# Causal attention with values as the stationary operand, alternating 64-row score tiles and router weights loaded over partitions

### What does this kernel compute?

```python
rw = _gating(hidden_states, sim_matrix, gates)                      # [token, 16]
q = jnp.einsum('bte,bted->btd', rw, jnp.einsum('btc,ecd->bted', hidden_states, q_proj))
# k and v alike, from k_proj and v_proj
scores = jnp.einsum('bqd,bkd->bqk', q, k) * scale
scores = jnp.where(causal, scores, -jnp.inf)
attn = jnp.einsum('bqk,bkd->bqd', jax.nn.softmax(scores, axis=-1), v)
mixed = attn[:, :, None, :] * rw[..., None]                         # [token, 16, 64]
return jnp.einsum('bted,edc->btc', mixed, o_proj)                   # added to x
```

### Which lines change?

`expert_front` turns `rw` with one more transpose for each chunk, and stores it by expert. `causal_attention` takes the 32 query tiles of both sequences in one unrolled order, with buffers for both. Each score chunk of 512 keys uses 64 rows of the array, even chunks the lower and odd chunks the upper half; `q` is loaded to both halves. The product with `v` has `v`, doubled to 128 columns, as the stationary operand and the turned probabilities as the moving one, so the result is turned already; VectorE multiplies it with `rwB`, the router weights of a tile, which DMA lays out over the partitions (512 KB for each tile, four buffers). The eight transposes of `mixed` go, and the division by the softmax sum moves to the addition to `x`. The moves of the probabilities alternate between ScalarE and VectorE.

```diff
+                def move_rw(c):
+                    act.wait_ge(rw_psum, c + 1)
+                    at_least(act, rw_out, c * 16)
+                    nc.scalar.activation(rwT[:], pX[0:TPC * NE, D:D + 128], ACT.Copy).then_inc(rwT_ready, 1)
...
+                def turn_rw(c):
+                    pe.wait_ge(rw_ready, c + 1)
+                    nc.tensor.transpose(pX[0:TPC * NE, D:D + 128], rw[:, c % 2, :, :].rearrange("p j e -> p (j e)"), ident[:]).then_inc(rw_psum, 1)
...
-                    products(c, 0, 0, PAIRS)
+                    products(c, 0, 0, PAIRS // 2)
+                    turn_rw(c)
+                    products(c, 0, PAIRS // 2, PAIRS)
...
-        qT, kT = s.sb("qT", [HD, L]), s.sb("kT", [HD, L])
-        v, rw, x = s.sb("v", [128, QT, HD]), s.sb("rw", [128, QT, NE]), s.sb("x", [128, QT, D])
+        qT, kT = s.sb("qT", [128, B, L]), s.sb("kT", [128, B, L // 2])
+        v, x = s.sb("v", [128, B, QT, 2, HD]), s.sb("x", [128, B, QT, D])
+        rwB = s.sb("rwB", [128, NRW, KO, TILE])
         probs = s.sb("probs", [128, 2, L])
-        probsT = s.sb("probsT", [128, 2, CH])
-        smax, nmax, ssum, rsum = (s.sb(n, [128, QT]) for n in ("smax", "nmax", "ssum", "rsum"))
-        attn, mixed = s.sb("attn", [128, 2, HD]), s.sb("mixed", [128, 2, NE, HD])
-        mixedT = s.sb("mixedT", [128, KO, TILE])
+        probsT = s.sb("probsT", [128, 4, CH])
+        smax, nmax, ssum, rsum = (s.sb(n, [128, UNITS]) for n in ("smax", "nmax", "ssum", "rsum"))
+        mixedT = s.sb("mixedT", [128, 2, KO, TILE])
...
+                    k_src = a["qkT"][HD:2 * HD, b * L:(b + 1) * L].rearrange("p (c h t) -> p h c t", h=2, t=CH)
+                    for h in range(2):
+                        sp.dma_start(qT[h * HD:(h + 1) * HD, b, :], a["qkT"][0:HD, b * L:(b + 1) * L]).then_inc(qk_in[b], 16)
+                        sp.dma_start(kT[h * HD:(h + 1) * HD, b, :].rearrange("p (c t) -> p c t", t=CH), k_src[:, h, :, :]).then_inc(qk_in[b], 16)
...
+                    for h in range(2):
+                        sp.dma_start(v[:, b, :, h, :], v_view[:, b * QT:(b + 1) * QT, :]).then_inc(v_in[b], 16)
...
+                def load_rw(u):
+                    at_least(sp, mix_ready, u - NRW + 1)
+                    src = a["rwT"][u * NE:(u + 1) * NE, :].rearrange("(g h) t -> h g t", h=2)
+                    for h in range(2):
+                        sp.dma_start(rwB[h * HD:(h + 1) * HD, u % NRW, :, :], src[h:h + 1, :, :].broadcast_to([HD, KO, TILE])).then_inc(rw_in[u % NRW], 16)
...
-                with sp.Fori(0, B - 1) as b:
-                    sp.wait_ge(s_psum, (b + 1) * QT)
-                    load_qk(b + 1)
-                    sp.wait_ge(attn_psum, (b + 1) * QT)
-                    load_v(b + 1)
-                    sp.wait_ge(mix_ready, (b + 1) * QT)
-                    load_rw(b + 1)
-                    store_x(b)
-                    sp.wait_ge(x_out, (b + 1) * 16 * QUARTERS)
-                    load_x(b + 1)
-                store_x(B - 1)
+                load_rw(2)
+                load_rw(3)
+                load_qk(1)
+                load_v(1)
+                load_x(1)
...
+                def move(u, g):
+
+                    n = FIRST[u] + g
+                    w = min(GRP, u % QT + 1 - g * GRP) * 128
+                    dve.wait_ge(pT_psum, n + 1)
+                    at_least(dve, attn_psum, n - 3)
+                    nc.vector.tensor_copy(probsT[:, n % 4, 0:w], pT[:, n % 2, 0:w]).then_inc(dve_moved, 1)
...
+                def spread(u):
+
+                    dve.wait_ge(rw_in[u % NRW], (u // NRW + 1) * 32)
+                    dve.wait_ge(attn_psum, FIRST[u + 1])
+                    at_least(dve, o_psum, u - 1)
+                    nc.vector.tensor_tensor(mixedT[:, u % 2, :, :], pA[:, 0:TILE].unsqueeze(1).broadcast_to([128, KO, TILE]), rwB[:, u % NRW, :, :], ALU.mult).then_inc(mix_ready, 1)
...
+                peak(0)
+                for u in range(UNITS):
+                    if u + 1 < UNITS:
+                        peak(u + 1)
+                    for g in range(GROUPS[u]):
+                        if not by_act(g):
+                            move(u, g)
+                    dve.wait_ge(exp_done, u + 1)
+                    spread(u)
+                    if u:
+                        add(u - 1)
+                add(UNITS - 1)
...
+                exponent(0)
+                for u in range(UNITS):
+                    for g in range(GROUPS[u]):
+                        if by_act(g):
+                            move(u, g)
+                    if u + 1 < UNITS:
+                        exponent(u + 1)
...
-                    def mixed_transposes(t):
-                        pe.wait_ge(mix_ready, b * QT + t + 1)
-                        src = mixed[:, t % 2, :, :].rearrange("p e d -> p (e d)")
-                        for hlf in range(2):
-                            bank_free("m", 2 * t + hlf)
-                            for i in range(4):
-                                m = 4 * hlf + i
-                                last = nc.tensor.transpose(pT[:, bank("m", 2 * t + hlf), i * 128:(i + 1) * 128], src[:, m * 128:(m + 1) * 128], ident[:])
-                            last.then_inc(mT_psum, 1)
...
-                            last = nc.tensor.matmul(pA[:, 0:HD], probsT[:, bank("p", n), i * 128:(i + 1) * 128], v[:, kt, :], start=(kt == 0), stop=(kt == t))
...
+                    for kc in range(GROUPS[u]):
+                        k0, w, h = kc * CH, min(CH, n - kc * CH), kc % 2 * HD
+                        last = nc.tensor.matmul(pS[:, k0:k0 + w], qT[h:h + HD, b, qt * 128:(qt + 1) * 128], kT[h:h + HD, b, kc // 2 * CH:kc // 2 * CH + w], start=True, stop=True)
...
+                        last = nc.tensor.matmul(pA[:, 0:TILE], v[:, b, kt, :, :].rearrange("p h d -> p (h d)"), probsT[:, n % 4, i * 128:(i + 1) * 128], start=(kt == 0), stop=(kt == qt))
+                    last.then_inc(attn_psum, 1)
...
+                scores(0)
+                pe.wait_ge(ident_in, 16)
+                for u in range(UNITS):
+                    if u + 1 < UNITS:
+                        scores(u + 1)
+                    turn(u, 0)
+                    for g in range(1, GROUPS[u]):
+                        turn(u, g)
+                        attend(u, g - 1)
+                    attend(u, GROUPS[u] - 1)
+                    if u:
+                        outputs(u - 1)
+                outputs(UNITS - 1)
```

More of the change, by code:

```diff
@@ L678, in expert_front @@
         qkT = s.sb("qkT", [128, CH])
+        rwT = s.sb("rwT", [TPC * NE, 128])
         NP = 4
@@ L687, in expert_front @@
         x1_out, qk_out = s.sem("x1_out"), s.sem("qk_out")
-        rw_out, v_out = ([s.sem(f"{n}_{par}") for par in ("even", "odd")] for n in ("rw_out", "v_out"))
+        rw_psum, rwT_ready, rw_out = s.sem("rw_psum"), s.sem("rwT_ready"), s.sem("rw_out")
+        v_out = [s.sem(f"v_out_{par}") for par in ("even", "odd")]
         const_set, simsq_ready, sim_psum, eps_ready, pow_sim, sim_ready, sig_ready = (s.sem(n) for n in (
@@ L697, in expert_front @@
         yT_view = a["yT"].rearrange("(m p) t -> p m t", p=128)
-        xr_view, x1_view, rw_view, v_view = (a[n].rearrange("(n p) d -> p n d", p=128) for n in ("xr", "x1", "rw", "v0"))
+        xr_view, x1_view, v_view = (a[n].rearrange("(n p) d -> p n d", p=128) for n in ("xr", "x1", "v0"))
         PAIRS = NE // 2
@@ L717, in store_rw @@
                 def store_rw(c):
-                    sp.wait_ge(rw_ready, c + 1)
-                    sp.dma_start(rw_view[:, c * TPC:(c + 1) * TPC, :], rw[:, c % 2, :, :]).then_inc(rw_out[c % 2], 16)
+                    sp.wait_ge(rwT_ready, c + 1)
+                    sp.dma_start(a["rwT"][c * TPC * NE:(c + 1) * TPC * NE, :], rwT[:]).then_inc(rw_out, 16)
                 def store_v(c):
@@ L739, in _ @@
                 load_y(1)
-                store_rw(0)
                 for c in range(NCH):
+                    store_rw(c)
                     if c:
@@ L748, in _ @@
                     store_v(c)
-                    if c + 1 < NCH:
-                        store_rw(c + 1)
                 store_qk(NCH - 1)
-                for sem in (x1_out, qk_out):
+                for sem in (x1_out, qk_out, rw_out):
                     sp.wait_ge(sem, 16 * NCH)
-                for sem in (*rw_out, *v_out):
+                for sem in v_out:
                     sp.wait_ge(sem, 16 * NCH // 2)
@@ L854, in gate_b @@
                     ch.step(nc.vector.reciprocal(total[:], total[:]))
-                    at_least(dve, rw_out[c % 2], c // 2 * 16)
+                    at_least(dve, rw_psum, c - 1)
                     nc.vector.tensor_tensor(rw[:, c % 2, :, :], expd[:], total[:, :].unsqueeze(2).broadcast_to([128, TPC, NE]), ALU.mult).then_inc(rw_ready, 1)
@@ L950, in _ @@
                 for c in range(NCH):
+                    move_rw(c)
                     if c:
@@ L964, in head_x @@
                         at_least(pe, lg_read, c * TPC)
```

(168 more changed lines are left out.)

64 lines of the change are left out of this document (2 added, 62 removed).

### Where does the old version spend its time?

One profiled execution on the slowest core, in us unless ns is written; L12 is line 12 of the kernel. 1 busy time (PEld: TensorE's weight loads), 2 busy tenths in 40 slices (PEclk: granted clock), 3 DMA queues, 4 the chain that ended last, 5 costly groups with the idle time before them and its releaser, 6 DMA issues. The chain is left out here.

```text
span 3745.0 us, 56124 instructions
## 1 busy us (share of the span) xinstructions
PE 3316.6 (89%) x18410; PEld 1673.7 (45%) x18410; DVE 2784.8 (74%) x4210; ACT 2237.7 (60%) x3978; POOL 956.6 (26%) x906
## 2 busy tenths in 40 slices
PE   7848898887999979896869999999999999977896
PEld 3327777776666647674312222222222222214664
DVE  6639999997666645454678888888888888834665
ACT  5659999997000002221238888888788888872342
POOL 7539999995000000001210000000000000001000
PEclk9979999999999989998969999999999999997998
DMA  3446434412111120202310000000000000001001
GB/s 129 171 136 185 118 97 102 102 50 76 50 54 53 36 62 1 70 12 72 91 44 14 20 18 20 14 22 14 21 14 21 14 20 16 11 18 57 23 22 45
DMA packets 187750, 198.15 MB, mean 53 GB/s; under 512 B 66962, under 2 KB 134162, under 8 KB 186708
## 3 DMA queue, kind: packets, MB, share of 16 engines
q1 hardware_dynamic: 187492, 194.79, 18.3%
HBM read 127.38 MB, written 67.37 MB: 52 GB/s over the span
## 5 line engine op out<-in xcount | busy, mean ns | idle before, releaser
L1721 DVE TENSOR_REDUCE attn_part_max<-attn_pM 128x1 f32<-128x1024 f32 x1024 | 1204.8, 1219 | 165.1 <-PE attn_pM L1776 161.9
L1701 ACT ACTIVATE attn_probs<-attn_pE 128x512 f32<-128x512 f32 x2048 | 1090.2, 597 | 207.0 <-PE attn_pE L1825 202.5
L1825 PE MATMUL attn_pE<-attn_q,attn_k_exp 128*128 128x512 bf16 x2048 | 629.5, 386 | 31.6 <-ACT attn_q L1673 24.7
L535 POOL TENSOR_TENSOR scan_dbu<-scan_du,scan_b_all 128x2048 f32<-128x2048 f32 x128 | 578.5, 4553 | 16.0 <-DVE scan_h L594 13.5
L1796 PE MATMUL attn_pA<-attn_probs,attn_v 128*32 128x512 f32 x4096 | 561.1, 605 | 0.0
L594 DVE TENSOR_TENSOR_SCAN scan_h<-scan_abar,scan_states,scan_dbu 128x512 f32<-128x512 f32 x384 | 458.8, 1265 | 0.1
L1825 PEld LDWEIGHTS attn_pE<-attn_q,attn_k_exp 128*128 128x128 bf16 x2048 | 139.0, 97 | 609.1 <-ACT attn_probs L1701 462.7
L608 PE MATMUL scan_hT<-scan_ident,scan_h 128*128 128x128 f32 x2048 | 323.4, 281 | 71.2 <-ACT scan_hcT L546 29.4
L559 ACT ACTIVATE scan_abar<-scan_delta,scan_decay 128x512 f32<-128x512 f32 x512 | 372.1, 727 | 18.2 <-DVE scan_h L594 18.1
L546 ACT ACTIVATE scan_hcT<-scan_hT,scan_c_t 128x512 f32<-128x512 f32 x512 | 367.1, 717 | 1.5 <-PE scan_hT L608 1.4
L1775 PE MATMUL attn_pM<-attn_k_exp,attn_q 64*128 64x512 bf16 x1024 | 326.7, 392 | 35.2 <-DMA attn_k_exp<-mid_k_parts 18.6
(11 more groups left out here) (274 smaller groups left out, 3841.4 us busy)
## 6 DMA issues: line engine op xcount, KB each, us to landing
scan_b_all<-mid_BC SPq DMA_DIRECT2D x32, 1024.0 KB, 9.9
attn_q<-mid_q_parts SPq DMA_DIRECT2D x224, 64.0 KB, 2.4
mid_gT<-front_gT SPq DMA_DIRECT2D x8, 1024.0 KB, 7.6
mid_uT<-front_uT SPq DMA_DIRECT2D x8, 1024.0 KB, 9.1
mid_dT<-front_dT SPq DMA_DIRECT2D x8, 1024.0 KB, 4.3
scan_delta<-mid_dT SPq DMA_DIRECT2D x8, 1024.0 KB, 7.6
scan_u_in<-mid_uT SPq DMA_DIRECT2D x8, 1024.0 KB, 9.8
scan_g<-mid_gT SPq DMA_DIRECT2D x8, 1024.0 KB, 5.5
```

Source lines behind the costliest of these rows:

```text
L535: nc.gpsimd.tensor_tensor(dbu[:, G % NDBU, :, :], du[:, u % 2, :, :], b_row, ALU.mult).then_inc(dbu_ready, 1)
L1701: nc.scalar.activation(probs[:, kt % 4, h, :], pE[:, bank(item), :], ACT.Exp, scale=SCALE).then_inc(exp_done, 1)
L1721: nc.vector.reduce_max(part_max[:, h, j, i:i + 1], pM[:, m % 2, :], AXIS_X).then_inc(max_read, 1)
L1825: nc.tensor.matmul(pE[:, bank(item), :], k_exp[:, par, kt * 128:(kt + 1) * 128], q[:, qc, h, :], start=True, stop=True).then_inc(e_psum, 1)
```

### How fast was the old version?

| | us |
|---|---|
| median of 3 runs | 3747.01 |
| profiled execution, its own time | 3746.78 |
| its span in the trace | 3745.0 |
| TensorE matmul busy in the span | 3316.6 (89%) |
| VectorE, ScalarE busy | 2784.8 (74%), 2237.7 (60%) |

### What did the forecast say?

The prediction took TensorE to bound causal attention and summed its terms as -45 - 21 + 12 + 10 + 10 - 8 = -42 us, giving 3705 us, range 3682 to 3742.

### Faster or slower?

Run time went down by 1.4%.

The kernel now takes 3691.95 us, the median of 4 runs (3690.19 to 3693.39), beside 3745.52 us for the kernel before: 53.6 us less, a ratio of 0.9861 with a 95% interval from 0.9843 to 0.9879. The profiled execution took 3693.39 us, its span is 3691.6 us.

The account below looks back on a forecast made before the run.

Parts of the forecast that it names:

- The transposes of the mixed tile: In causal attention, removing the transposes of mixed takes off 35.2 us busy and 7.2 us of waiting, about 45 us in all.
- The score halves: In causal attention's scores, neighbouring passes of different 64-row halves overlap, so 20 passes shrink to 14, saving 21 us of 69.2.
- The product with the values: In causal attention, the product with v streams 128 columns instead of 64, at 0.15 us per record, adding 12 us.
- The queue at the start: At the start of causal attention, about 12 MB queued ahead of the fifth tile's router weights stalls it, adding 10 us.
- Waits for the moves of the probabilities: In causal attention, probability moves wait behind VectorE's maximum, adding 10 us.
- Running the sequences through: In causal attention, running the two sequences through without a break saves some 8 us between them.
- The rw transposes of the front: In the front, the rw transposes were put at nothing.

### Why was the prediction right, and where its terms were off?

The main cause: the change takes work off TensorE, which sets the pace of causal attention. In the stage, from its first score to the next stage's first matmul, TensorE's busy time fell from 317.36 to 270.42 us and its idle time hardly, from 50.8 to 47.8 us; the stage went from 368.2 to 318.2 us and the kernel from 3745.52 to 3691.95. With three things put back in the changed kernel (scores on one half of the array, eight transposes per tile, a drain between the sequences) it took 0.9998 of the time before. Each alone lengthened the stage by 19.4, 26.0 and 5.6 us. The prediction said 42 us less, 3705 us, and named these three; 53.6 us came, inside its range. The mechanism was right. Of the terms, some were right in size for the wrong reason, and one was missing:

- **The transposes of the mixed tile, forecast at 45 us.** The sum had taken the records' 35.2 us for 240 of 256 and the 7.2 us of waits ahead of them. Eight transposes per tile put back in the changed kernel cost the stage 26.0 us: one group of eight holds TensorE for 0.87 us, though its records are about 1.04 us long, because they overlap with what follows. The waits that went along with the transposes were larger than the sum had them, 10.4 us for VectorE's spread and 7.0 us for ScalarE's moves. 26.0 and 17.4 make 43.4 us, argued rather than shown for the waits: the right size, split differently.
- **The score halves, forecast at 21 us.** The records fell from 69.2 to 46.1 us, and with all chunks back on one half the stage grew by 19.4 us. The size was right, and that was luck, for the step behind it was wrong: the sum let only neighbouring passes of different halves overlap, three pass times for two chunks and 14 for 20 in all. In the changed kernel one full chunk (first line) takes as long as two on different halves:

```profile
1536.91 1.12 PE L1230 MATMUL causal_pS<-causal_kT,causal_qT 64*128 64x512 f32 x2
1564.90 1.13 PE L1230 MATMUL causal_pS<-causal_kT,causal_qT 64*128 64x512 f32 x4
```

  On one half the two took 1.98 us. So the whole second chunk is hidden, and with that the same sum would have shrunk 20 passes to 12 and saved 28 us. It also counted every chunk as full, but the last chunk of most tiles is shorter, and hiding it saves less. The two errors seem to have cancelled; that is argued and not shown by a run. The order matters too: put alone into the kernel before, the same halves took 13.3 us off the stage, since the shorter scores no longer covered VectorE's spread product, and TensorE's wait for it grew from 10.4 to 16.4 us.
- **The product with the values, forecast at +12 us.** Its 544 records went from 69.3 to 78.1 us, 8.8 us more. That is 0.144 us each, where 0.15 had been estimated; doubling the streamed columns from 64 to 128 cost far less than twice. This is read from the two traces and wasn't run alone.
- **The queue at the start, forecast at +10 us.** The fifth tile's router weights did come late, behind the second sequence's loads; VectorE waited 11.78 us. Issuing those loads later made the stage 9.9 us shorter. Right.
- **Waits for the moves of the probabilities, forecast at +10 us.** TensorE's wait for them went from 1.9 to 16.2 us, so +14. The prediction laid it to VectorE's maximum; 10.7 us of it end with ScalarE's moves, which stand behind no maximum, and 5.5 us with VectorE's, which do. By the order of the two programs, output products had covered the chain of turn, move and multiply before, and no longer do. This wasn't run alone.
- **Running the sequences through, forecast at -8 us.** A drain put back between them lengthened the stage by 5.6 us. The kernel took 0.9875 of the time before with it and 0.9861 without; the intervals overlap, so this rests on the two traces.
- **The rw transposes of the front, put at nothing.** The first score starts at 1370.50 us, and it started at 1370.40 before.
- **The step that was left out.** The sum counted no gain at the start. Before (first two lines), one semaphore held VectorE's first mask until `w_o` was in, 21.0 us, and TensorE stood 8.57 us between the first two scores; with a semaphore for each load (third line) that wait is 1.56 us:

```profile
1378.38 0.30 DVE L1131 TENSOR_TENSOR causal_pS<-causal_pS,causal_above 128x128 f32<-128x128 f32 x1 [21.03 <-DMA causal_w_o<-in_w_o]
1379.74 1.22 PE L1207 MATMUL causal_pS<-causal_kT,causal_qT 64*128 64x256 f32 x2 [8.57 <-ACT causal_probs L1196]
1372.89 1.19 PE L1230 MATMUL causal_pS<-causal_kT,causal_qT 64*128 64x256 f32 x2 [1.56 <-ACT causal_probs L1202]
```

  New waits for `v` (1.6 us) and `w_o` (0.8 us) follow it, so 4.6 us are left, about half of what the late router weights cost. This too is read from the two traces and wasn't run alone.

One fall in busy time is no gain at all. The output products, the same 512 records in both, went from 127.6 to 119.8 us busy. Before (first three lines, with the transposes ahead) they ran as twelve and four records with other work between, after (last line) as sixteen:

```profile
1409.63 1.09 PE L1227 MATMUL causal_pT<-causal_ident,causal_mixed 128*128 128x128 f32 x8 [0.32 <-DVE causal_mixed L1149]
1410.97 2.86 PE L1237 MATMUL causal_pO<-causal_w_o,causal_mixedT 128*128 128x256 f32 x12 [0.25 <-ACT causal_mixedT L1188]
1414.10 1.03 PE L1237 MATMUL causal_pO<-causal_w_o,causal_mixedT 128*128 128x256 f32 x4
1512.30 3.62 PE L1262 MATMUL causal_pO<-causal_w_o,causal_mixedT 128*128 128x256 f32 x16
```

All of these ran at the full clock. Two groups show 3.89 us and one shows 3.62, since each group's last record overlaps with what follows; from the start of a group to the start of the next work it is 2.70 and 0.87 us before and 3.55 us after, the same.

The terms don't close. Those that the forecast named come, as measured, to 43.4 + 19.4 + 5.6 - 8.8 - 9.9 - 14.3 = 35.4 us, and the stage became 50.0 us shorter. The start gives 4.6 of the missing 14.6; about 10 us stay open. One reason is that the waits count idle time only from a record's modelled end on: from the first transpose above to the output product 1.34 us pass, where 0.87 and a wait of 0.25 make 1.12, and the waits of the new order are short in the same way. So that the rest nets to nothing is shown, by the kernel with the three things put back, and how it is made up is not. The other 3.4 us of the gain lie in the unchanged full attention; the runs of the kernel before alone spread over more than that.

### What carries over to other kernels?

Where one engine is busy nearly all the time, price a change by what it takes off that engine, by how far the next start moves (0.87 us here) and not by the length of overlapping records (1.04 us). Busy time can fall with nothing gained, as it did where two groups of output products became one. Before shortening a piece of such an engine's work, ask what it covers: the score halves gave 19.4 us in an order where nothing waited behind them, and 13.3 us where the next product's input wasn't ready earlier. When all loads are issued up front, put them in the order of their first use; with the second sequence's loads behind the first tiles' weights the stage of this kernel was another 9.9 us shorter.

### What was not expected of the hardware?

A float32 product with a 128x128 stationary operand cost hardly more with 128 streamed columns than with 64. The first line is of the kernel before, the second of the changed one:

```profile
1462.87 1.00 PE L1256 MATMUL causal_pA<-causal_v,causal_probsT 128*128 128x64 f32 x8
1519.04 1.06 PE L1253 MATMUL causal_pA<-causal_probsT,causal_v 128*128 128x128 f32 x8
```

In these groups of eight records, with no wait ahead and transposes behind, the next work started 0.84 us (at 1463.71) and 0.90 us (at 1519.94) after the first record, 0.105 and 0.112 us for each. In the changed kernel only two such groups stood without a wait, though. The others at the full clock came behind one, and there the next work, where it did not wait itself, started 0.99 to 1.00 us after the first record.

Two 64-row halves of the array overlapped in float32 too, with three or four chunks of 512 columns in 1.98 us, where four had taken up to 3.70 us one after the other. A second chunk beside the first was free (1.13 beside 1.12 us), and a fourth beside the third.
